# Front of a transformer-like chain: normalisations on ScalarE, steps placed singly, four row slots

### What does this kernel compute?

```python
# x: [16, 256, 128] float32, 4096 tokens; every step normalises x over its last axis first
x = x + 0.5 * L0_ffn(layernorm(x))      # 256 -> 512 -> 512 -> 128, weights are +1 and -1
x = x + L0_attn(layernorm(x))           # linear attention, 32 heads, below
x = x + 0.5 * L0_ffn(layernorm(x))
x = x + 0.5 * L1_ffn(layernorm(x))      # 8 experts, the best 2 of each token
x = x + L1_attn(layernorm(x))           # softmax attention in two stages
x = x + 0.5 * L1_ffn(layernorm(x))

def L0_ffn(x):
    h = s0 * concatenate([x, -x]) @ sign(k0); h = relu(h) * 2
    h = s1 * h @ sign(k1);                    h = relu(h) * 2
    return s2 * h @ sign(k2)

def L0_attn(x):
    q, k, v = relu(x @ qkv_weight.T)          # 32 heads of 4 columns
    kv, ksum = sum_n(k v), sum_n(k)           # per batch entry and head
    return (kv q) / (ksum q + 1e-15) @ proj_weight.T + proj_bias

def L1_ffn(x):
    topw, sel = top_k(x @ Wr + br, 2)         # softmax over the two
    return sum of topw * (gelu(x @ W1[e] + b1[e]) @ W2[e] + b2[e])
```

### What was edited?

All normalisations of the front move from GpSimd (subtract, multiply) to ScalarE (one activation with scale and bias for each tile), as single events with places of their own. VectorE adds an aggregation of the batch statistics for each tile, and the statistics that stay on GpSimd have 8 operations in place of 13. In the linear attention tokens become the partitions of the numerator and the denominator: the products are 160 columns wide, the denominator has 32 columns instead of 128, and the ratio is transposed by a new event (`l_flip`). The routing is split in `g_lg`, `g_pick`, `g_mark` and `g_rank`, the scatter in two halves, and the rows have four slots. Each event has its own place, counted in fifths of a pass from the start of its chunk's pass; the last three chunks have places of their own.

```diff
-STATS_OPS = 13
+STATS_OPS = 8
+
+
+LIN_AT = {"l_xn": (7, 9, 9, 11,), "bias": (15,), "l_turn": (12,), "l_kv": (13, 14,), "l_q": (15,), "l_sum": (15,), "l_num": (17, 18,), "l_flip": (21,), "l_proj": (24,)}
+ROUTE_AT = {"g_rows": (8, 9, 10, 10,), "g_turn": (13,), "g_lg": (13,), "g_pick": (13,), "g_mark": (14,), "g_rank": (16,), "scatter": (16, 17,)}
+LAST_ROUTES = {13: {"g_rows": (8, 9, 10, 10,), "g_turn": (14,), "g_lg": (14,), "g_pick": (17,), "g_mark": (17,), "g_rank": (19,), "scatter": (21, 21,)}, 14: {"g_rows": (7, 9, 9, 10,), "g_turn": (11,), "g_lg": (14,), "g_pick": (14,), "g_mark": (16,), "g_rank": (16,), "scatter": (16, 19,)}, 15: {"g_rows": (8, 8, 11, 11,), "g_turn": (13,), "g_lg": (13,), "g_pick": (17,), "g_mark": (17,), "g_rank": (18,), "scatter": (19, 19,)}}
+XN_AT = (-6, -6, -5, -4)
+XN_STAT_AT = -10
+SPAN = 5
...
+    for c, at in enumerate(A_AT):
+        for what, slots in LIN_AT.items():
+            for e, slot in enumerate(slots):
+                put(at, slot, what, c, e)
+        put(at, slot, "bn", c, 2)
+        put(at, slot, "stat", c, 2)
     for c, at in enumerate(B_AT):
-        late = {14: ((1, 2), (1, 3), (1, 4)), 15: ((1, 5), (1, 5), (1, 5)), 13: ((2, 0), (2, 1), (2, 2))}
-        for (step, slot), what in zip(late.get(at, ((2, 0), (2, 2), (2, 4))), ("g_turn", "g_lg", "g_rank")):
-            beside.setdefault((at + step, slot), []).append((what, c, 0))
+        for what, slots in LAST_ROUTES.get(at, ROUTE_AT).items():
+            for e, slot in enumerate(slots):
+                put(at, slot, what, c, e)
+    for n in range(2, PASSES):
+        if n in A_AT:
+            put(n, XN_STAT_AT, "bn", CHUNK_OF[n], 0)
+            put(n, XN_STAT_AT, "stat", CHUNK_OF[n], 0)
+        for j, slot in enumerate(XN_AT):
+            put(n, slot, "xn", n, j)
...
-        yield from side(n, 2)
         if n + 1 < PASSES:
             yield "turn_x", n + 1, 0
-            yield from ready(n + 2)
+        yield from side(n, 2)
...
+    for when in sorted(beside):
+        if when >= SPAN * PASSES:
+            yield from beside[when]
...
-                    mm = pe.matmul(out[:, 256 * half:256 * half + 256], b.kv[:, t, 0:P], b.kv[:, t, P:3 * P],
+                    mm = pe.matmul(out[:, KVW * half:KVW * half + KVW], b.kv[:, t, 0:P], b.kv[:, t, P:P + KVW],
                                    start=j == 0, stop=j == 1)
             mm.then_inc(s["dve_full"], 1)
         elif what == "l_num":
-            pe.wait_ge(s["act_free"], ACT_TURN["l_q", c, 0] + 1)
-            rhs = b.qT[:, SEQ * e:SEQ * e + SEQ]
-            pe.matmul(out[:, SEQ:2 * SEQ], b.kvm[:, e, P:2 * P], rhs, start=True, stop=True)
-            pe.matmul(out[:, 0:SEQ], b.kvm[:, e, 0:P], rhs, start=True, stop=True).then_inc(s["dve_full"], 1)
+            if e == 0:
+                pe.wait_ge(s["act_free"], ACT_TURN["l_q", c, 0] + 1)
+            for j in range(2):
+                t = 2 * e + j
+                mm = pe.matmul(out[:, KVW * j:KVW * j + KVW], b.qT[:, P * t:P * t + P], b.kvm[:, e, :], start=True, stop=True)
+            mm.then_inc(s["dve_full"], 1)
+        elif what == "l_flip":
+            pe.wait_ge(s["dve_free"], DVE_TURN["l_num", c, 1] + 1)
+            for t in range(CT):
+                mm = pe.transpose(out[:, P * t:P * t + P], b.ratio[:, t, :], b.ident[:, :])
+            mm.then_inc(s["act_full"], 1)
         elif what == "l_proj":
+            pe.wait_ge(s["act_free"], ACT_TURN["l_flip", c, 0] + 1)
             for t in range(CT):
-                mm = pe.matmul(out[:, P * t:P * t + P], b.ratio[:, P * t:P * t + P], b.wp0[:, :], start=True, stop=True)
+                mm = pe.matmul(out[:, P * t:P * t + P], b.ratioT[:, P * t:P * t + P], b.wp0[:, :], start=True, stop=True)
...
+    def normalised(out, t):
+        return nc.scalar.activation(out, b.x[:, t, :], ACT.Identity, bias=b.ln[:, 0, t:t + 1], scale=b.ln[:, 4, t:t + 1])
+
+    def stats_are_in(c, layer):
+        act.wait_ge(s["stat"], STATS_OPS * (STAT_TURN[c, layer] + 1))
+
     for what, c, e in FRONT:
         if what in ACT_EVENTS:
             act.wait_ge(s["act_full"], ACT_TURN[what, c, e] + 1)
             src = bank[:, ACT_BANK, :]
 
-        if what == "turn_x":
+        if what == "xn":
+            if e == 0:
+                stats_are_in(CHUNK_OF[c], 0 if c in A_AT else 2)
+                if c > 0:
+                    act.wait_ge(s["xt_full"], c)
+            ins = normalised(b.xn[:, e, :], CT * CHUNK_OF[c] + e)
+            if e == CT - 1:
+                ins.then_inc(s["xn_ready"], 1)
+            if c == 0 and e == CT - 1:
+                act.wait_ge(b.loaded["ffn"], 16 * b.n_loads["ffn"])
+                act.wait_ge(b.signs, 5)
+                nc.scalar.activation(b.k1[:, :, :], b.k1u[:, :, :], ACT.Identity, bias=b.sc[:, 12:13],
+                                     scale=b.sc[:, 10:11]).then_inc(b.weights_ready, 1)
+        elif what == "l_xn":
+            if e == 0:
+                stats_are_in(c, 1)
+                if c > 0:
+                    act.wait_ge(s["act_full"], ACT_TURN["l_turn", c - 1, 0] + 1)
+            ins = normalised(b.l_xn[:, e, :], CT * c + e)
+            if e == CT - 1:
+                ins.then_inc(s["l_xn"], 1)
+        elif what == "g_rows":
+            if e == 0:
+                stats_are_in(c, 3)
+                if c == 0:
+                    act.wait_ge(b.cleared, 16 * CLEARS)
+                if c >= RING:
+                    act.wait_ge(m[f"rows_{c % RING}"], 128 * (c // RING))
+                    act.wait_ge(s["act_full"], ACT_TURN["g_turn", c - RING, 0] + 1)
+            t = CT * c + e
+            ins = nc.scalar.activation(b.rows[c % RING][:, e, :, 0:C], b.x[:, t:t + 1, :].to_broadcast([P, 2, C]),
+                                       ACT.Identity, bias=b.ln[:, 0, t:t + 1], scale=b.ln[:, 4, t:t + 1])
+            if e == CT - 1:
+                ins.then_inc(m["xn_ready"], 1)
...
-        mean, diff, var, spare, r, t = (b.ln[:, k, tiles] for k in range(6))
-        even, odd = b.bn[:, tiles, 0:3], b.bn[:, tiles, 3:6]
+        shift, whole, minus, t, r = (b.ln[:, k, tiles] for k in range(5))
+        mean, var = b.mv[:, tiles, 0], b.mv[:, tiles, 1]
         pool.wait_ge(b.bn_done, CT * (BN_TURN[c, layer] + 1))
-        nc.gpsimd.tensor_tensor(mean, even[:, :, 1], odd[:, :, 1], ALU.add).then_inc(done, 1)
-        nc.gpsimd.tensor_tensor(diff, even[:, :, 1], odd[:, :, 1], ALU.subtract).then_inc(done, 1)
-        nc.gpsimd.tensor_tensor(var, even[:, :, 2], odd[:, :, 2], ALU.add).then_inc(done, 1)
+        nc.gpsimd.tensor_scalar(whole, var, LN_EPS, None, ALU.add).then_inc(done, 1)
+        nc.gpsimd.tensor_scalar(minus, mean, -1.0, None, ALU.mult).then_inc(done, 1)
+        pool.wait_ge(done, n + 2)
+        nc.gpsimd.tensor_tensor(r, whole, b.half_power[:, 0:CT], ALU.pow).then_inc(done, 1)
         pool.wait_ge(done, n + 3)
-        nc.gpsimd.tensor_scalar(mean, mean, 0.5, None, ALU.mult).then_inc(done, 1)
-        nc.gpsimd.tensor_tensor(diff, diff, diff, ALU.mult).then_inc(done, 1)
-        nc.gpsimd.tensor_scalar(var, var, 1.0 / C, LN_EPS, ALU.mult, ALU.add).then_inc(done, 1)
+        nc.gpsimd.tensor_tensor(t, r, r, ALU.mult).then_inc(done, 1)
+        pool.wait_ge(done, n + 4)
+        nc.gpsimd.tensor_tensor(t, t, whole, ALU.mult).then_inc(done, 1)
+        pool.wait_ge(done, n + 5)
+        nc.gpsimd.tensor_scalar(t, t, -0.5, 1.5, ALU.mult, ALU.add).then_inc(done, 1)
         pool.wait_ge(done, n + 6)
-        nc.gpsimd.tensor_scalar(diff, diff, 0.25, None, ALU.mult).then_inc(done, 1)
+        nc.gpsimd.tensor_tensor(r, r, t, ALU.mult).then_inc(done, 1)
         pool.wait_ge(done, n + 7)
-        nc.gpsimd.tensor_tensor(var, var, diff, ALU.add).then_inc(done, 1)
-        pool.wait_ge(done, n + 8)
-        nc.gpsimd.tensor_tensor(r, var, b.half_power[:, 0:CT], ALU.pow).then_inc(done, 1)
-        pool.wait_ge(done, n + 9)
-        nc.gpsimd.tensor_tensor(t, r, r, ALU.mult).then_inc(done, 1)
-        pool.wait_ge(done, n + 10)
-        nc.gpsimd.tensor_tensor(t, t, var, ALU.mult).then_inc(done, 1)
-        pool.wait_ge(done, n + 11)
-        nc.gpsimd.tensor_scalar(t, t, -0.5, 1.5, ALU.mult, ALU.add).then_inc(done, 1)
-        pool.wait_ge(done, n + 12)
-        nc.gpsimd.tensor_tensor(r, r, t, ALU.mult).then_inc(done, 1)
-        pool.wait_ge(done, n + 13)
-
-    def normalised(out, t):
-        return nc.gpsimd.tensor_scalar(out, b.x[:, t, :], b.ln[:, 0, t:t + 1], b.ln[:, 4, t:t + 1],
-                                       ALU.subtract, ALU.mult)
...
-            for j in range(CT):
-                t = CT * c + j
-                nc.gpsimd.tensor_scalar(b.xrow2[:, c % 2, j, :, 0:C], b.x[:, t:t + 1, :].to_broadcast([P, 2, C]),
-                                        b.ln[:, 0, t:t + 1], b.ln[:, 4, t:t + 1], ALU.subtract, ALU.mult)
-            nc.gpsimd.tensor_copy(b.xrow2[:, c % 2, :, :, C].bitcast(U32), b.own_rows[:, CT * c:CT * c + CT, :]
```

(164 more changed lines are left out.)

### Where does the old version spend its time?

One profiled execution on the slowest core, in us unless ns is written; L12 is line 12 of the kernel. 1 busy time (PEld: TensorE's weight loads), 2 busy tenths in 40 slices (PEclk: granted clock), 3 DMA queues, 4 the chain that ended last, 5 costly groups with the idle time before them and its releaser, 6 DMA issues.

```text
span 1774.2 us, 32744 instructions
## 1 busy us (share of the span) xinstructions
PE 1429.4 (81%) x9906; PEld 1083.5 (61%) x9906; DVE 1026.7 (58%) x2701; ACT 831.9 (47%) x1417; POOL 692.0 (39%) x1275
## 2 busy tenths in 40 slices
PE   5999977527995368999999999999999884329991
PEld 4777765427995145666666666666666553319991
DVE  3676664331223655778777777887777774422224
ACT  3433322103553234667666666666666652105550
POOL 5887678863553122222211122222121001745551
PEclk9999998758998568999999999999999996559996
DMA  6600000006774301111111100111110000136774
GB/s 197 280 1 1 1 13 25 27 29 188 226 230 144 107 30 51 39 46 44 44 44 44 35 24 30 44 44 44 44 44 16 16 1 10 52 103 212 226 224 147
DMA packets 94846, 138.85 MB, mean 78 GB/s; under 512 B 13955, under 2 KB 71819, under 8 KB 92706
## 3 DMA queue, kind: packets, MB, share of 16 engines
q1 hardware_dynamic: 84050, 120.32, 21.5%
q0 software_dynamic: 9088, 16.88, 2.7%
q10 hardware_dynamic: 1616, 0.53, 0.1%
HBM read 88.71 MB, written 50.79 MB: 79 GB/s over the span
## 4 chain that ended last, share of the span: by engine, by line
PE 47%; DVE 6%; ACT 4%; issue 3%; DMA 3%; POOL 3%; SPq 0%; ACTq 0%; POOLq 0%; DVEq 0%
PE banks L1158 11%; PE banks L1173 11%; PE banks L1133 11%; PE banks L663 4%; PE banks L673 4%; POOL sorted L595 3%; ACT work L1268 3%; PE banks L1180 2%; DVE x L861 2%; PE banks L1139 2%; DVE m_rec L1394 1%; PE banks L1198 1%; DMA shared<-mixed 1%; DVE m_own L1394 1%; ACT q_rec L1263 1%
## 5 line engine op out<-in xcount | busy, mean ns | idle before, releaser
L1268 ACT ACTIVATE work<-banks 128x1024 f32<-128x1024 f32 x384 | 377.7, 1024 | 99.6 <-PE banks L1158 98.7
L1394 DVE TENSOR_REDUCE m_rec<-banks 128x2 fp32r<-128x512 f32 x512 | 335.0, 684 | 74.3 <-PE banks L1133 73.2
L1363 POOL TENSOR_SCALAR parts<-shared,headmask 96x256 fp32r<-96x256 f32 x256 | 117.5, 475 | 463.5 <-PE banks L1139 346.0
L706 ACT ACTIVATE work<-banks,work 128x256 f32<-128x256 f32 x312 | 147.7, 473 | 203.2 <-PE banks L663 203.2
L1133 PE MATMUL banks<-wide,q_rec 96*128 96x512 f32 x512 | 227.9, 453 | 5.3 <-DVE m_rec L1394 4.6
L602 POOL DMA_INDIRECT mixed<-shared,row_index x156 | 153.3, 983 | 168.2 <-DVE shared L836 140.6
L1394 DVE TENSOR_REDUCE m_own<-banks 128x2 fp32r<-128x512 f32 x256 | 170.0, 686 | 49.2 <-PE banks L1133 48.7
L673 PEld LDWEIGHTS banks<-work 128*128 128x128 f32 x1248 | 187.6, 192 | 15.8
L663 PE MATMUL banks<-xn,work 128*128 128x256 f32 x624 | 189.2, 388 | 0.0
L673 PE MATMUL banks<-work 128*128 128x128 f32 x1248 | 188.7, 275 | 0.0
L1158 PE MATMUL banks<-q_rec,wide 128*128 128x256 f32 x1024 | 176.7, 295 | 10.4 <-ACT q_rec L1263 6.5
(11 more groups left out here) (252 smaller groups left out, 2403.4 us busy)
## 6 DMA issues: line engine op xcount, KB each, us to landing
work<-in_experts SPq DMA_DIRECT2D x78, 578.0 KB, 4.0
sorted<-shared SPq DMA_DIRECT2D x16, 1032.0 KB, 17.0
xb<-sorted SPq DMA_DIRECT2D x78, 129.0 KB
shared<-mixed SPq DMA_DIRECT2D x16, 512.0 KB, 3.9
shared<-draft_k SPq DMA_DIRECT2D x48, 128.0 KB, 2.6
shared<-draft_q SPq DMA_DIRECT2D x48, 128.0 KB, 2.6
shared<-draft_rq SPq DMA_DIRECT2D x48, 128.0 KB, 2.6
draft_k<-splits SPq DMA_DIRECT2D x16, 256.0 KB, 2.0
```

Source lines behind the costliest of these rows:

```text
L706: nc.scalar.activation(b.h[:, n % 2, m, :], bank[:, m, 0:SLOTS], ACT.Gelu, bias=b.wb[:, n % DEPTH, 1024 + m:1025 + m]).then_inc(s["z_gelu" ...
L1268: nc.scalar.activation(b.p[:, k.slot("unit", P_SLOTS), :].rearrange("p (a n) -> p a n", a=2), bank[:, st:st + 2, :], ACT.Exp, scale=SCALE) ...
L1363: ins = nc.gpsimd.tensor_scalar(b.k_own[0:QK, 4 * g + h, :], b.k_parts[:, g, 0:SEQ], b.headmask[0:QK, h:h + 1], 1.0, ALU.mult, ALU.mult)
L1394: nc.vector.reduce_max(cols[:, t, at:at + 2 * step:step], src.rearrange("p (a n) -> p a n", a=2), AX.X).then_inc(s["s_free"], 1)
```

### How long did it take before?

| what | value |
|---|---|
| time, median of 3 | 1777.93 us |
| the profiled execution: time, span | 1776.04 us, 1774.2 us |
| TensorE (PE) busy | 1429.4 us, 81% of the span |
| VectorE (DVE) | 1026.7 us, 58% |
| ScalarE (ACT) | 831.9 us, 47% |
| GpSimd (POOL) | 692.0 us, 39% |

### What did the forecast say?

The front's passes were taken as bound by TensorE in the linear half and GpSimd in the routing half. Terms 56 (routing) + 8 (linear) - 3 (tail) = 61 us less, so 1716 us, between 1692 and 1744.

### Faster or slower?

Change in run time: -4.4%.

The changed kernel takes 1699.37 us (1696.0 to 1701.65, 4 runs) against 1776.85 us before (4 runs): 0.956 of the time, interval 0.9534 to 0.9587, so 77.5 us less.

What follows compares the result with a forecast made beforehand.

Steps and rivals of the forecast that it cites:

- Routing half: Front's routing passes: GpSimd's chunk falls from about 22.3 to 13 us, TensorE's 15.5 is next; eight passes save about 56 us.
- Linear half: Front's linear-attention passes: narrower products save only what added transposes cost; 3.1 us idle per 44 can go, perhaps 8 us.
- The tail: Last addition to first expert load: 24 scatters behind the last net product, 37.2 us grows to about 40, a loss of 3.
- the other side: Front: ScalarE behind late statistics delays rectifiers, TensorE stalls over 7 us every pass; about 1795 us; chance of slower 0.05.

### Why was the prediction right, and which of its steps were not?

**The main cause.** The kernel gets 77.5 us faster mainly because TensorE no longer waits for normalised tiles: they left GpSimd's list and stand in ScalarE's, at places where their statistics are already in. A smaller part, 16 us, is the new form of the linear attention. Up to the last addition the change saves 76.0 us. From 36 us to there TensorE was idle 58.8 us before and 7.1 after, and busy 271.3 us at a granted clock of 0.92 before and 246.9 at 0.99 after, each a mix of its levels of 1.2 and 2.4 GHz. In a kernel with all of the change but the new form of the linear attention it was idle 17.7 us and busy 252.3 at 0.99. So about 60 of the 76 us come without that form, 41 of idle time and 19 of busy time; the latter goes with the higher clock, and with a little routing that now stands behind the last addition (1230 records of TensorE against 1255). 16 us come with that form.

Neither half of the move works alone. With the normalisations back on GpSimd at the new places the kernel took 1815.86 us; with them on ScalarE but in blocks right behind the statistics (xn two passes ahead), nearly all else as changed, 1766.42; with them on ScalarE in the old kernel, at its old places, 1929.75. The first two keep the shorter statistics, the four slots, the finer routing and the new linear attention, so these don't bring the gain without the move and its places; what each is worth beside them stays open, but for the linear attention.

Before the change TensorE stood 44.8 us waiting for GpSimd's normalised rows; after it that wait is gone. 15.8 us of it lay in the tail, which got no shorter all the same, as more scatters now stand in it. The clock went with the waits: before, in such a wait, TensorE was busy 0.51 of 5 us, and in the next 5 us it was granted 0.50:

```profile
282.00:287.00 5.00, 0.51 (x5) 0.27 (x3) 2.16 (x6) 0.60 (x1) 4.89 (x5) 0.89 0.00 0
287.00:292.00 5.00, 4.65 (x13) 3.89 (x14) 0.00 (x0) 0.70 (x2) 4.51 (x8) 0.50 0.00 0
```

A step that waits in an engine's list holds what stands behind it. With the blocks right behind the statistics, ScalarE stood 3.01 us before one normalisation until the last operation of the statistics had ended, with its rectifiers behind it. The Trainium skill (Trainium Architecture — The Big Picture, Inside one NeuronCore) has each engine run an instruction stream of its own and meet the others only at semaphores; the trace agrees, with these 3.01 us.

**Routing half: the mechanism held, the count did not.** The prediction held that GpSimd's 22.3 us a chunk paced this half, that TensorE's 15.5 us would take over, and that eight passes would save 7 us each, 56 in all. Routing passes went from 22.4 us on average (the three before the last) to 14.75, a saving of 7.7. But only three passes are like that: passes 10 and 11, counted from 0, still carried linear attention and saved 1.7 us together, while the last pass alone saved 25.4 us (38.47 to 13.02), because the old one held the routing of two chunks and waited 15.0 us for rows in it. The sum came to 50.1 us, so the term was 6 us too large.

**Linear half: the term was mis-sized.** The prediction put the whole gain there at 8 us and said that narrower products would save only what the added transposes cost. The gain up to the addition of pass 9 was 25.9 us. Not all of it is a cheaper pass: passes 2 and 3 saved 10.8 us (21.01 to 14.06 and 21.09 to 17.29), because the new places put the linear attention later, and passes 10 and 11, into which it now reaches further, saved little (23.29 to 21.09, and 15.54 to 16.08). Each of passes 4 to 9 saved about 2.45 us. With the old form of the linear attention put back alone the kernel took 1715.34 us, 16 us more, and a pass of the linear half 1.92 us more: about half of that is TensorE's own time (0.99 us), half idle time (0.93 us), in which TensorE waits for VectorE's ratio. The reciprocal of 256 elements takes 1753 ns, that of 64 takes 553. That this form also shortens a wait was not seen.

**The tail was right.** It was to grow from 37.2 to about 40 us, with 24 scatters behind the last product; it took 39.8. The scatters run one behind the other, 0.96 us each with 0.30 between. With the normalisations in blocks of four at late places the net ended 2.6 us earlier and the first load came 0.28 us earlier, so this chain of scatters, and not the net, sets the end of the front there.

**ScalarE in order: the other side was real, its price near, its cause in part.** The prediction's strongest case against itself had ScalarE stand behind late statistics in every pass and gave it about 1795 us, 79 above the forecast. The new places avoid it: from 36 us on, ScalarE waits 8.0 us for the statistics of l_xn and the rows in the whole front. With blocks right behind the statistics it waits 72.7 us, and the kernel takes 1766.42, 67 us above the changed one. The cause named, half chunks of scatters ahead of the statistics, is only part: in the linear half, where nothing is scattered, VectorE's batch statistics and the chain of eight small operations on GpSimd (3.06 us in one pass) are enough.

**Single steps and four slots.** With four normalisations in a row at late places the kernel took 1695.74 us, no different from the 1699.37 with single steps. What the four slots are worth alone stays open; no run had fewer at the new places.

In sum: 25.9 + 50.1 - 2.6 = 73.4 us in the front, against 8 + 56 - 3 = 61 forecast. One term was 18 us too small and one 6 too large, so the misses partly cancelled, and how the gain falls to the two halves hangs on the cut at pass 9, across which the change moves work. About 5 us more lie in stages the change doesn't touch; that part varies by as much from kernel to kernel (1363.3 to 1371.9 us).

### What carries over to other kernels?

When work moves to another in-order engine, move its place in that engine's list too: it has to stand behind the point where its inputs are ready, or everything after it waits (67 us here). Count what an engine does and also what stands ahead of each step: with the normalisations back on GpSimd, that engine was busy 23 of 44 us and still held TensorE for 80 us over the front. Read each pass by itself before multiplying one saving by the number of passes.

### What was not expected of the hardware?

The same normalisation on GpSimd took 786 to 804 ns a tile of 128x128 as subtract and multiply (before), and 446 to 449 ns as multiply and add (with the normalisations put back on GpSimd in the changed kernel); rows of 128x256 took 1220 and 554 ns. Shapes, types and the two operand columns of 128 partitions are the same, and no run changed the operations alone; the power in the statistics took 1043 and 1064 ns in the two traces, so the engine as such was not faster. From 128 to 256 elements out, multiply and add takes 106 ns more, 0.8 ns an element, and subtract and multiply 434 ns more, 3.4 ns an element. The Trainium skill, GPSIMD Engine Reference, Engine selection, puts GpSimd's elementwise work with one input near line rate: the trace agrees for multiply and add (0.8 ns an element) and not for subtract and multiply (3.4 ns).

After the change ScalarE's activation took 486 to 490 ns for a tile and 600 ns for rows of 128x256 (mean ns, 0 to 330 us):

```profile
L360 ACT ACTIVATE xn<-x,ln 128x128 f32<-128x128 f32 x64 | 29.1, 486 | 10.8 <-POOL ln L452 10.8
...
L400 ACT ACTIVATE shared<-x,ln 128x256 f32<-128x256 f32 x16 | 9.2, 600 | 0.0
```

So GpSimd with multiply and add was the quicker of the two. Against that pair the speed of one normalisation is not what ScalarE brought; it brought a list other than the one in which statistics and scatters stand. Whether multiply and add on GpSimd, at places made for its own list, would have done as much, no run here shows.
